# Moving two joint blocks and a key part from the end of a kernel into the last steps of its layers

## What was changed

In the last four steps of the layers, the key part is done for images 0, 1 and 2 (steps 17, 18, 19) and the rest of the joint block for images 0 and 1 (steps 18, 19). The products of the joint weights move from step 17 to step 16. The end's loop starts two steps later and leaves those parts out. The diff, cut (the streams of the other engines get their parts in the same manner):

```diff
 # TensorE's stream in the layers
                 stage(s - 3, scores, 7)
-                joint(s, LEAVES + 3, J.sum_over_tokens, 0)
                 stage(s - 2, scores_for_max, 7)
                 stage(s - 4, mlp_down)
-                joint(s, LEAVES + 2, turn_first_image)
                 stage(s - 2, turn_maxima)
-                joint(s, LEAVES + 1, turn_joint_weights)
+                joint(s, LEAVES, turn_joint_weights)
+                joint(s, LEAVES + 1, turn_first_image)
+                joint(s, LEAVES + 2, J.turn_rows, 1)
+                joint(s, LEAVES + 3, J.turn_rows, 2)
                 stage(s - 3, values, 1, 0)
                 stage(s - 3, values, 1, 1)
-                joint(s, LEAVES + 3, J.with_values, 0)
-                joint(s, LEAVES + 3, J.key_value_sums, 0)
-                joint(s, LEAVES + 2, J.gram_products, 0)
+                joint(s, LEAVES + 2, first_query_output)
+                joint(s, LEAVES + 3, J.query_output, 1)
+                joint(s, LEAVES + 1, J.gram_products, 0)
+                joint(s, LEAVES + 2, J.gram_products, 1)
+                joint(s, LEAVES + 3, J.gram_products, 2)
...
-                joint(s, LEAVES + 1, joint_weight_products)
+                joint(s, LEAVES + 2, J.attend, 0)
+                joint(s, LEAVES + 3, J.attend, 1)
                 stage(s - 2, scores, 2)
+                joint(s, LEAVES, joint_weight_products)
...
+                joint(s, LEAVES + 1, J.sum_over_tokens, 0)
+                joint(s, LEAVES + 2, J.sum_over_tokens, 1)
+                joint(s, LEAVES + 3, J.sum_over_tokens, 2)
+                joint(s, LEAVES + 2, J.turn_attention, 0)
+                joint(s, LEAVES + 3, J.turn_attention, 1)
                 stage(s - 3, turn_second)
...
+                joint(s, LEAVES + 1, J.with_values, 0)
+                joint(s, LEAVES + 2, J.with_values, 1)
+                joint(s, LEAVES + 3, J.with_values, 2)
...
+                for f in range(2):
+                    joint(s, LEAVES + 2, J.mlp_up, 0, f)
+                    joint(s, LEAVES + 3, J.mlp_up, 1, f)
                 stage(s - 3, mlp_up)
+                for f in range(2, FD):
+                    joint(s, LEAVES + 2, J.mlp_up, 0, f)
+                    joint(s, LEAVES + 3, J.mlp_up, 1, f)
+                joint(s, LEAVES + 1, J.key_value_sums, 0)
+                joint(s, LEAVES + 2, J.key_value_sums, 1)
+                joint(s, LEAVES + 3, J.key_value_sums, 2)
...
                 stage(s - 2, values, 0, 1)
+                joint(s, LEAVES + 2, J.mlp_down, 0)
+                joint(s, LEAVES + 3, J.mlp_down, 1)
 # VectorE's stream in the layers
                 stage(s - 4, mlp_residual)
+                joint(s, LEAVES + 3, J.joint_residual, 0)
...
-                joint(s, LEAVES + 2, J.square_norms, 0)
...
                 stage(s - 3, softmax_divided)
                 stage(s - 3, attention_residual)
+                joint(s, LEAVES + 1, J.square_norms, 0)
+                joint(s, LEAVES + 2, J.square_norms, 1)
+                joint(s, LEAVES + 3, J.square_norms, 2)
+                joint(s, LEAVES + 2, J.over_query_norms, 0)
+                joint(s, LEAVES + 3, J.over_query_norms, 1)
...
+                stage(s - 3, second_norm)
+                joint(s, LEAVES + 1, J.over_key_norms, 0)
+                joint(s, LEAVES + 2, J.over_key_norms, 1)
+                joint(s, LEAVES + 3, J.over_key_norms, 2)
...
+            J.joint_residual(1)
 # the end
-NORMED_EARLY, KEYED_EARLY = 3, 1
+NORMED_EARLY, KEYED_EARLY, JOINED_EARLY = 3, 3, 2
...
+    def joint_stage(n, task, *which):
+        if n >= JOINED_EARLY:
+            stage(n, task, *which)
+
-    STEPS = range(1, NB + 7)
+    STEPS = range(3, NB + 7)
```

More of the change, by code:

```diff
@@ L626, in _ @@
                     J.final_rstd(s - LEAVES)
-                joint(s, LEAVES + 3, J.joint_rstd, 2)
-                if LEAVES <= s < LEAVES + NORMED_EARLY:
-                    J.final_affine(s - LEAVES)
                 stage(s - 3, second_rstd)
@@ L632, in _ @@
                     M.fill_stacks()
-                joint(s, LEAVES + 1, J.joint_rstd, 0)
-                joint(s, LEAVES + 2, J.joint_rstd, 1)
+                joint(s, LEAVES + 1, J.one_over_key_norms, 0)
+                joint(s, LEAVES + 2, J.one_over_key_norms, 1)
+                joint(s, LEAVES + 3, J.one_over_key_norms, 2)
+                joint(s, LEAVES + 1, J.one_over_query_norms, 0)
+                joint(s, LEAVES + 2, J.one_over_query_norms, 1)
+                joint(s, LEAVES + 3, J.one_over_query_norms, 2)
+                if LEAVES <= s < LEAVES + NORMED_EARLY:
+                    J.final_affine(s - LEAVES)
+                joint(s, LEAVES + 2, J.add_attention, 0)
+                joint(s, LEAVES + 3, J.add_attention, 1)
+                if LEAVES <= s < LEAVES + NORMED_EARLY:
+                    J.joint_rstd(s - LEAVES)
                 if s == 2:
@@ L647, in _ @@
                     M.turn_weights(pool, s - 2)
-                joint(s, LEAVES + 2, J.one_over_key_norms, 0)
-                joint(s, LEAVES + 3, J.one_over_query_norms, 0)
         @block.vector
@@ L778, in _ @@
                 stage(s - 2, maximum, 7)
-                joint(s, LEAVES + 3, J.joint_norm, 2)
-                joint(s, LEAVES + 3, J.key_products, 0)
                 stage(s - 4, mlp_residual)
+                joint(s, LEAVES + 3, J.joint_residual, 0)
                 if LEAVES <= s < LEAVES + NORMED_EARLY:
                     leave_layers(s - LEAVES)
-                joint(s, LEAVES + 2, J.square_norms, 0)
+                joint(s, LEAVES, copy_turned_weights)
                 if LEAVES <= s < LEAVES + NORMED_EARLY:
@@ L790, in _ @@
                 stage(s, first_norm)
-                joint(s, LEAVES + 1, copy_turned_weights)
                 stage(s - 3, softmax_divided)
                 stage(s - 3, attention_residual)
+                joint(s, LEAVES + 1, J.square_norms, 0)
[3 more added lines that the diff above has]
+                joint(s, LEAVES + 3, J.over_query_norms, 1)
+                joint(s, LEAVES, copy_weight_products)
                 if s < 2:
@@ L806, in _ @@
                 stage(s - 1, maximum, 1)
+                stage(s - 3, second_norm)
+                joint(s, LEAVES + 1, J.over_key_norms, 0)
+                joint(s, LEAVES + 2, J.over_key_norms, 1)
+                joint(s, LEAVES + 3, J.over_key_norms, 2)
                 if LEAVES <= s < LEAVES + NORMED_EARLY:
                     J.joint_statistics(s - LEAVES)
-                stage(s - 3, second_norm)
-                joint(s, LEAVES + 2, J.over_key_norms, 0)
                 if s >= 2:
@@ L820, in _ @@
                 stage(s - 1, maximum, 6)
-                joint(s, LEAVES + 1, copy_weight_products)
-                joint(s, LEAVES + 1, J.joint_norm, 0)
-                joint(s, LEAVES + 2, J.joint_norm, 1)
+                joint(s, LEAVES + 1, J.key_products, 0)
+                joint(s, LEAVES + 2, J.key_products, 1)
+                joint(s, LEAVES + 3, J.key_products, 2)
+                if LEAVES <= s < LEAVES + NORMED_EARLY:
+                    J.joint_norm(s - LEAVES)
+            J.joint_residual(1)
         @block.scalar
@@ L904, in _ @@
             for s in range(STEPS):
+                joint(s, LEAVES + 1, J.turned_rows, 0)
+                joint(s, LEAVES + 2, J.turned_rows, 1)
+                joint(s, LEAVES + 3, J.turned_rows, 2)
+                joint(s, LEAVES + 2, J.copy_w, 0)
+                joint(s, LEAVES + 3, J.copy_w, 1)
                 stage(s, first_scaled)
@@ L916, in _ @@
                 stage(s - 2, exponential, 5)
+                joint(s, LEAVES + 1, J.copy_m, 0)
+                joint(s, LEAVES + 2, J.copy_m, 1)
+                joint(s, LEAVES + 3, J.copy_m, 2)
+                joint(s, LEAVES + 2, J.turned_attention, 0)
+                joint(s, LEAVES + 3, J.turned_attention, 1)
                 stage(s - 3, second_scaled)
-                joint(s, LEAVES + 2, J.copy_m, 0)
                 stage(s - 2, exponential, 6)
+                for f in range(2):
+                    joint(s, LEAVES + 2, J.hidden, 0, f)
+                    joint(s, LEAVES + 3, J.hidden, 1, f)
                 stage(s - 3, hidden)
-                joint(s, LEAVES + 1, J.turned_rows, 0)
-                joint(s, LEAVES + 2, J.scale_output, 0)
+                for f in range(2, FD):
+                    joint(s, LEAVES + 2, J.hidden, 0, f)
+                    joint(s, LEAVES + 3, J.hidden, 1, f)
+                joint(s, LEAVES + 1, J.scale_output, 0)
+                joint(s, LEAVES + 2, J.scale_output, 1)
+                joint(s, LEAVES + 3, J.scale_output, 2)
                 stage(s - 2, exponential, 7)
@@ L949, in scores_for_max @@
                     pe.wait_ge(stacked[p], STACK_DMAS * (k + 1))
+                    if i == ITEMS - 1:
+                        pe.wait_ge(gram_ready, 1)
                 if i == 0 and u == 1:
@@ L1068, in turn_joint_weights @@
```

(41 more changed lines are left out.)

## What the kernel has to compute

```python
for i in range(DEPTH):                      # 4 layers, on the 197 image tokens
    y = layernorm(h, ln1_w[i], ln1_b[i])
    q, k, v = heads(y @ qkv_w[i] + qkv_b[i])
    h = h + (softmax(q k^T * scale) v) @ proj_w[i] + proj_b[i]
    y = layernorm(h, ln2_w[i], ln2_b[i])
    h = h + gelu(y @ fc1_w[i] + fc1_b[i]) @ fc2_w[i] + fc2_b[i]
h = concatenate([layernorm(h, norm_w, norm_b), text])
x = _layernorm(h)                           # the joint block
q, k, v = _l2norm(x @ wq), _l2norm(x @ wk), x @ wv
kv = sum over tokens of k * v               # "the key part"
attn = (q * kv) @ wo + x
h = h + relu(attn @ w1 + b1) @ w2 + b2 + attn
h = h + experts(_layernorm(h))              # gate, top 2 of 8, two layers each
```

## Where the time went without the edit

| | |
|---|---|
| time, median of 3 runs | 421.35 us (419.94 to 425.22) |
| profiled execution | 422.63 us, span 420.8 us on its slowest core |
| PE busy | 339.7 us (81%) |
| DVE busy | 276.6 us (66%) |
| ACT busy | 209.4 us (50%) |
| POOL busy | 112.5 us (27%) |

### Profiler output for the unedited kernel

How to read it: one execution, slowest core, us unless ns; L and a number is a source line. 1 busy time by engine, 2 the same in 40 slices (tenths; PEclk the granted TensorE clock), 3 DMA queues, 4 the chain that set the end, 5 groups by cost and what they waited for, 6 DMA issues and landing times. The chain is left out here.

```text
span 420.8 us, 8697 instructions; the slowest of 8 cores (413.3 to 420.8 us)
## 1 busy us (share of the span) xinstructions
PE 339.7 (81%) x3007; PEld 281.9 (67%) x3007; DVE 276.6 (66%) x937; ACT 209.4 (50%) x429; POOL 112.5 (27%) x215
## 2 busy tenths in 40 slices
PE   0879968898888988889988797644598999999991
PEld 0869855686666766666776685442476779987991
DVE  7443556777776777677757666340337689999980
ACT  1324133787676776778867664331034254442430
POOL 4040020335423444234232224250433312010000
PEclk9987969999999999999989979955698899999997
DMA  4952513243333122122111200000000113030400
GB/s 101 147 94 84 153 44 115 64 130 93 92 95 109 53 68 76 51 63 56 47 30 50 60 2 1 2 1 0 1 2 0 32 78 109 2 108 6 130 16 14
DMA packets 32421, 25.02 MB, mean 59 GB/s; under 512 B 7146, under 2 KB 31059, under 8 KB 31865
## 3 DMA queue, kind: packets, MB, share of 16 engines
q1 hardware_dynamic: 31222, 23.78, 21.6%
q10 hardware_dynamic: 1155, 0.68, 0.7%
HBM read 14.01 MB, written 0.60 MB: 35 GB/s over the span
## 5 line engine op out<-in xcount | busy, mean ns | idle before, releaser
L660 DVE TENSOR_REDUCE att_negm<-bank 99x2 f32<-99x394 f32 x128 | 69.6, 564 | 23.9 <-PE bank L955 21.7
L835 ACT ACTIVATE att_E<-bank 99x396 f32<-99x396 f32 (+1 forms) x128 | 59.6, 504 | 20.0 <-PE bank L940 19.5
L940 PE MATMUL bank<-qst,kst 114*99 114x198 f32 (+1 forms) x256 | 52.1, 301 | 1.4 <-ACT att_E L835 0.8
L955 PE MATMUL bank<-kst,qst 112*99 112x198 f32 x256 | 50.0, 288 | 1.3 <-DVE att_negm L660 0.9
L940 PEld LDWEIGHTS bank<-qst,kst 114*99 114x99 f32 (+1 forms) x256 | 35.8, 182 | 11.8 <-issue 5.0
L955 PEld LDWEIGHTS bank<-kst,qst 112*99 112x99 f32 x256 | 35.2, 174 | 7.6 <-issue 4.7
L575 POOL TENSOR_TENSOR att_ve<-att_mv,eps 99x2 f32<-99x2 f32 x16 | 3.1, 195 | 112.3 <-DVE att_mv L674 112.3
L975 PE MATMUL bank<-att_E,vblk 98*32 98x198 f32 (+1 forms) x512 | 28.8, 343 | 0.9 <-ACT att_E L835 0.9
L975 PE MATMUL bank<-att_E,oblk 98*32 98x198 f32 (+1 forms) x512 | 27.8, 333 | 0.0
L349 PE MATMUL bank<-emb_w,emb_img 112*98 112x128 f32 x128 | 25.1, 369 | 1.7 <-ACT emb_img L191 1.7
L989 PE MATMUL bank<-ident,att_xn 99*128 99x99 f32 x32 | 6.4, 284 | 23.3 <-DVE att_xn L682 23.3
(11 more groups left out here) (220 smaller groups left out, 850.2 us busy)
## 6 DMA issues: line engine op xcount, KB each, us to landing
qst<-att_parts SPq DMA_DIRECT2D x96, 49.5 KB, 2.3
kst<-att_parts SPq DMA_DIRECT2D x96, 49.5 KB, 2.3
tail_spread<-weights_dram SPq DMA_DIRECT2D x4, 1096.0 KB, 5.7
emb_img<-in_x_dram SPq DMA_DIRECT2D x12, 196.0 KB, 6.9
tail_ew<-in_L_ffn_w_dram SPq DMA_DIRECT2D x16, 128.0 KB, 2.2
layers_fc<-in_L_tok_fc_w_dram SPq DMA_DIRECT2D x1, 512.0 KB
layers_fc<-in_L_tok_fc_w_dram SPq DMA_DIRECT2D x2, 256.0 KB
tail_w<-in_L_attn_w_dram SPq DMA_DIRECT2D x2, 256.0 KB
```

The source lines that it names most:

```text
L660: dve.tensor_reduce(negm[p][:, c_, g::PAIRS], src, AX.X, ALU.max, negate=True).then_inc(maxed, 1)
L835: act.activation(E[c_][0:nk, g, :, :], score_bank[u % 2][0:nk, 0:2 * NTP].rearrange("p (j t) -> p j t", j=2), ACT.Exp, scale=HD ** -0.5).t ...
L940: mm = pe.matmul(score_bank[u % 2][0:nk, j * NTP:(j + 1) * NTP], kst[q4][j][0:GUARD + 2, g, c_ * CP:c_ * CP + nk], qst[q4][0:GUARD + 2, g, :],
L955: mm = pe.matmul(max_bank[u % 2][0:CP, j * NTP:(j + 1) * NTP], qst[q4][0:GUARD, g, c_ * CP:(c_ + 1) * CP], kst[q4][j][0:GUARD, g, :], star ...
```

## Expected

The prediction took a chain across engines, not one engine, to bound the changed stretch. It set 21 us off the end against 17 us added in the layer steps: 4 us faster, 417 us, range 408 to 425.

## Measured

Run time went up by 2.0%.

The changed kernel takes 431.47 us (median of 4 runs, 430.81 to 432.36) against 423.29 us for the kernel before: a ratio of 1.0202, 95% interval 1.0148 to 1.0256, or 8.2 us more. The forecast was 417 us, with a range up to 425 us.

A forecast was written before the change was run, and what follows sets the result against it.

The forecast's parts named there:

- 21 us off the end: End, up to its first expert layers: 21 us of its 45 us go, as two steps and part of a third leave.
- 2 us for image 0's key part: Layers, beside item 14: image 0's key part lengthens that nearly full step by about 2 us.
- A chain across engines bounds this stretch, not one engine.: Last layer steps and the end's first steps: a chain across engines sets the time; TensorE is busy 4.49 of 10 us.
- 45 us in the end: End, before the change: 45 us from its first work at 297.51 to the chain's first expert layers at 342.48.
- 24 us stay: End, ahead of the experts: image 3's norms and key part, image 0's expert norm and gates, image 2's joint block, 24 us.
- Step 18 grows by 6 us: Step with item 15's chain: turning, scaling and down-projection wait behind image 1's norms and image 0's, 6 us more.
- the last step by 9 us: Last layer step, 282.67 to 289 us before: gets a whole joint block and a whole key part, about 9 us more.
- almost empty: Last layer step before the change, 282.67 to 289 us: said to hold almost no work.
- The gap of 8.5 us ahead of the end stays.: Between the layers and the end's first work at 297.51 us: the 8.5 us gap stays.
- The sum: 21 us less, 17 us more.: Both moved steps together: 21 us off the end, 17 us more in the layers, 4 us faster, 417 us.
- Slower if the last steps stay at half clock: Last two layer steps: item 15's chain grows 12 us, last step runs to 20 us; 428 us; over 2% slower 0.08.

## Afterwards

### Why the prediction was wrong

**The main cause of the slowdown** is the last step of the layers. Image 2's key part and image 1's joint block, in that step, make it 14.6 us longer (8.9 to 23.5 us from item 15's down-projection to the start of the end), and the end is only 7.4 us shorter for it (32.7 to 25.3 us up to its first expert layer). With these two parts alone put back into the end, the kernel took 420.8 us instead of 431.5 us: more than the whole loss of 8.2 us. In the end the two had a companion. Image 3's final and joint norm, a chain of VectorE and GpSimd, comes first there, and image 0's expert norm behind it: in the changed kernel 323.4 to 331.8 us. With the parts in place TensorE is busy for 6.07 of the end's first 9 us, and without them for 0.19 us. The norms stay whether the parts are there or not: image 0's expert norm reached TensorE 13.4 us after the end's start with the parts in place and 8.6 us without them. So the end does not get shorter by the parts' length; and in the last layer step the parts run beside little else, item 15's down-projection and the residuals of item 15 and image 0 (1.0 us of TensorE, 1.1 us of VectorE). With image 3's norms moved into the last step too, so that they overlap the parts again, the kernel took 427.3 us, and the end's first stretch was 20.2 us instead of 25.3 us. That the last step costs the time is shown by the kernel without its two parts; that the missing overlap is the reason is read from the traces and agrees with the kernel with the norms moved.

In the forecast's sum two terms failed: 21 us off the end, of which 14.7 us came, and 2 us for image 0's key part, which with the step ahead of it cost 8.6 us.

Point by point:

- *A chain across engines bounds this stretch, not one engine.* Right: every engine's busy time is as before within 1%, and the kernel is 2% slower. Putting item 14's instructions ahead of most of image 0's key part in step 17 gave nothing (432.0 us). Doing the like for items 14 and 15 in steps 17 and 18 took 1.4 and 1.7 us off by the medians of two such kernels (430.1 and 429.8 us); their ratios to the kernel before, 1.011 and 1.013 instead of 1.020, would give up to 4 us. So the order in the streams is at most a part of the loss.
- *Of 45 us in the end, 24 us stay, so 21 us go.* What stays came out near (25.3 us measured, from the end's first instruction), though the 24 us were put down without a sum; what was there was not right, and this step failed. The 45 us ran to the expert layers that the chain names, on the slowest core. The first expert layer of that core came 2 us earlier, at 340.35 us, and on seven of eight cores it came 40.1 us after the end's start; the slowest core alone took 43.0 us. So 14.7 us went, 6 us less than forecast; counted from the 43.0 us it is 17.7 us, still too little.
- *Image 0's key part lengthens step 17 by 2 us.* This step failed too: step 17 grew by 5.9 us, and step 16 by 2.7 us by the median, for which nothing was set down, with the products of the joint weights (2.0 us of TensorE) now in it; on four cores, and by the median in every other kernel with this move, it was 1.9 us. With that key part alone moved (420.6 us) steps 16 and 17 were nearly as long, and the two steps behind them 9.6 us shorter than before, so by itself this was no loss; the forecast had neither side of it.
- *Step 18 grows by 6 us, the last step by 9 us.* 6.9 and 9.3 us: the sizes were right, in part by luck. The last step was not almost empty: without image 0's key part it fell from 14.2 to about 9 us, and the two parts that came cost 14.6 us; the forecast set down neither. Step 18's growth was paid for: in the kernel with only the last step's two parts put back into the end (420.8 us) it cost 11.5 us (13.9 to 25.4 us) and took 10.3 us off the end (43.0 to 32.7 us), compared with the kernel in which image 0's key part alone was moved (420.6 us). Of the 10.3 us, 3 us may be the clock, as the same end took 40.1 us in the kernel before.
- *The gap of 8.5 us ahead of the end stays.* Up to the end's first instruction it did: 8.3 us before and 7.5 us after, from TensorE's last matmul in the layers. But TensorE's first work in the end had been the turning of image 1's rows, which needed no norm and came 0.2 us later. Now it was a transpose that waits for image 0's expert norm, 8.6 us later, so that TensorE stood still for 16.1 us.
- *The sum: 21 us less, 17 us more.* Measured by stages 14.7 us less and 24.7 us more. Of the 14 us between the two sums, 6.3 us lie in the end and 6.6 us in steps 16 and 17. The sum was made for both moved steps at once. Made for each by itself, the second could have shown up as a bad trade: it adds a chain to an empty step and takes it from a stretch that another chain fills anyway.
- *Slower if the last steps stay at half clock, with 12 us in step 18 and 20 us in the last step.* The side was right, the way was not: in the changed kernel step 18 ran at a granted clock of 0.87 and the last step at 0.76 on the slowest core, and step 18 grew by 6.9 us.

What stays open: with the norms moved, about half of the loss is gone. The other half was not split further between the order in the streams, the end's later waits and the lower clock in the last step and behind the end's empty start. Nor were the norms moved with the two parts still in the end, which would show how much of their 4.2 us comes from the overlap.

### What to carry to other kernels

Before moving work out of a stretch, ask what runs beside it there: if another chain stays behind, the stretch shortens by less than the moved work's length (here by 7.4 us, for work that took 14.6 us at its new place), and the moved work must find a new companion. Price each moved step by itself against the kernel without it; here the step with image 1's key part and image 0's joint block was even (420.6 and 420.8 us), the one with image 2's key part and image 1's joint block lost 10.7 us, and the forecast of both together was a small gain. And read the length of a stretch on all cores, from the first instruction of its kind, not from the chain of the slowest core.

### What the runs showed of the hardware that was not expected

The granted clock differs between cores that run the same instructions. In a kernel in which item 14's work stands ahead of image 0's key part, step 17 took 16.89 us on core 2 and 19.38 us on core 1. TensorE's windows on core 1, up to and after the start of the gram products (255.53 us):

```profile
251.90:255.50 3.60, 1.95 (x26) 1.34 (x19) 1.88 (x6) 1.79 (x5) 0.71 (x1) 1.00 0.01 2
255.50:259.00 3.50, 3.24 (x13) 2.16 (x12) 1.65 (x12) 1.18 (x4) 0.89 (x2) 0.54 0.00 0
```

and on core 2 (gram products at 257.35 us):

```profile
253.70:257.30 3.60, 1.94 (x27) 1.34 (x19) 1.88 (x6) 1.76 (x5) 0.71 (x1) 1.00 0.01 2
257.30:260.80 3.50, 2.69 (x18) 2.00 (x17) 2.27 (x18) 2.25 (x6) 0.89 (x2) 1.00 0.00 0
```

With the same busy time in the 3.6 us ahead (1.95 and 1.94 us), the clock fell to nearly its lower level, 1.2 GHz, on one core and stayed at 2.4 GHz on the other; the gram products took 2.52 us on the first and 1.46 us on the second. The same shows in the changed kernel's last step, 22.56 us on core 4 (granted clock 0.94 from 298.2 to 320.7 us) and 25.12 us on core 3 (0.76). So a term of 2 to 3 us in a thinly filled step is within what the clock does by itself, and it is a reason to look at all cores.

Even a median over the cores can carry such a term. The end's program is the same in the kernel before and in the kernel with image 0's key part alone moved one step forward. Up to its first expert layer it took 40.1 us on seven of eight cores in the first, and 43.0 us on seven of eight in the second. In the second kernel core 0 took 40.06 us (from 288.8 us on) and core 1 took 43.04 us (from 292.9 us on). In the window from 305 to 315 us both had a granted clock of 1.00, with TensorE busy for 8.00 and 8.69 us; in the next one core 0 kept it and core 1 fell to 0.68 (core 0, then core 1):

```profile
315.00:325.00 10.00, 9.17 (x68) 7.72 (x68) 7.77 (x54) 3.59 (x12) 3.44 (x5) 1.00 0.13 36
315.00:325.00 10.00, 8.72 (x37) 6.72 (x37) 5.63 (x30) 4.53 (x13) 1.40 (x2) 0.68 0.01 2
```

After the empty start of the end in the changed kernel (clock 0.50), image 3's gram products took 2.88 us, against 1.54 us for image 1's in the middle of step 18. The Trainium skill, in TensorE: Matmul & The Clock Gate, section "What's actually happening", says that the throttled state is the default and that activity releases it; these rows agree.
